# Last causal attention of a decoder: four heads abreast with keys-by-queries scores

## The diff under test

The stage `l3a` becomes a class of its own, `NarrowSelf`. Eight quads of four heads (four per batch) lie on the four groups of 32 rows. Scores with queries on partitions are still made, but VectorE takes only the masked maxima of them. TensorE transposes the negated maxima of a quad (`turn_peaks`), VectorE adds them to a spare row of the queries, and TensorE makes the scores a second time, already shifted, with keys on partitions (`shifted`). ScalarE exponentiates those from PSUM, GpSimd zeroes what lies above the diagonal in the diagonal tiles (a multiply with 0 or 1 as uint32), and TensorE weighs values that have columns of ones for the sums (`weigh`). The probabilities are no longer transposed or copied. TensorE's queue puts pairs of scores for maxima of the next two quads between shifted scores and weighting, through a ring of three banks, and the batches follow each other without a break. The zeroing of the values moves to GpSimd, and three calls that serve the taps of `l3x` move: ScalarE's curves from unit `early + 2` to `early - 2` of `l2f`, and VectorE's reciprocal from `early + 10` to unit 6 (`early` is 16).

```diff
--- before.py
+++ after.py
-                  ("spare_rows", 4), ("even_slots", 1), ("odd_slots", 1), ("eps_squared", 1)])
+                  ("spare_rows", 4), ("even_slots", 1), ("odd_slots", 1), ("eps_squared", 1),
+                  ("kept_rows", 2), ("kept_keys", P)])
...
+class NarrowSelf:
+    SLOTS = (0, 2, 1, 3)
+    SPARE = (24, 24, 24, 0)
+    WINDOW = (48, 0, 64, 16)
+    QUADS, STEPS = 4 * B, 3
+    PARTS = {"a": (0, 1), "b": (2,), "c": (3,)}
+    KEYS = (((0, 0),), ((1, 0), (3, 384)), ((2, 0),))
+    def __init__(self, c, ln, index, s):
+        self.c, self.ln, self.index, self.s = c, ln, index, s
+        self.norm = ln.use(c.x, c.h, (c.x_ready, 2 * index + 2))
+        self.q, self.q_slots = c.part(0, N), c.part(N, 4, S)
+        self.k_spare = c.part(3072, 2, N)
+        self.mask = c.part(5120, S)
+        self.out, self.expanded = c.part(5632, 2, S), c.part(6656, S)
+        self.recips = c.part(7168, 16, 4)
+        self.v = c.part(10240, NT, 384)
+        self.peaks = [c.turned_probs[:, 0, :], c.turned_probs[:, 1, :], c.bent[:, 0, :]]
+        self.scratch = c.part(7680, 4, S)
...
+    def order(self):
+        part = lambda n, p, pairs=(0, 1): [(p, n, i) for h in pairs for i in (2 * h, 2 * h + 1)] if n < self.QUADS else []
+        keys = part(0, "a") + part(0, "b") + part(0, "c") + part(1, "a") + [("turn", 0)] + part(1, "b")
+        for n in range(self.QUADS):
+            keys += part(n + 1, "c") + part(n + 2, "a", (0,)) + ([("turn", n + 1)] if n + 1 < self.QUADS else [])
+            keys += part(n + 2, "a", (1,)) + {4: [("sums", 0, 1)], 5: [("end", 0)]}.get(n, [])
+            keys += part(n + 2, "b") + {2: [("sums", 0, 0)], 4: [("spread", 0)], 6: [("sums", 1, 0)]}.get(n, [])
+        keys += [("sums", 1, 1), ("spread", 1), ("end", 1)]
+        taken, total = [], 0
+        for key in keys:
+            total += key[0] != "end"
+            taken.append(total)
+        return {key: k for k, key in enumerate(keys)}, taken
+    def slot(self, n):
+        return self.SLOTS[n % 4]
+    def version(self, n):
+        return 0 if self.slot(n) < 3 else 1
+    def peaks_of(self, n):
+        return self.peaks[(0, 1, 0, 2)[n % 4]]
+    def ring(self, key):
+        return self.c.bank[4 if key == ("end", B - 1) else self.places[key] % 3]
...
+    def probs(self, g):
+        return (self.c.probs if g % 2 == 0 else self.c.hidden)
+    def wait_free(self, pe, key):
+        k = self.places[key] - 3
+        if k >= 0:
+            if self.places.get(("end", 0)) == k:
+                pe.wait_ge(self.c.x_ready, 2 * self.index + 3)
+            else:
+                pe.wait_ge(*self.ring_taken.at(self.taken[k]))
...
+        def scores(n, part, pairs=(0, 1)):
+            if n >= self.QUADS:
+                return
+            b = n // 4
+            if part == "a" and 0 in pairs:
+                pe.wait_ge(*self.q_slots_ready.at(n + 1))
+                pe.wait_ge(*self.k_spare_ready.at(2 * b + self.version(n) + 1))
+            for i in (i for h in pairs for i in (2 * h, 2 * h + 1)):
+                self.wait_free(pe, (part, n, i))
+                if n == 0 and part == "a" and i == 2:
+                    pe.wait_ge(*self.v_taken.at(2))
+                group = slice(32 * i, 32 * i + 32)
+                for qt in self.PARTS[part]:
+                    at = P if qt == 1 else 0
+                    last = c.mm(self.ring((part, n, i))[:, at:at + (qt + 1) * P],
+                                self.q_slots[group, n % 4, qt * P:(qt + 1) * P],
+                                self.k_spare[group, self.version(n), b * S:b * S + (qt + 1) * P])
+                last.then_inc(self.ring_filled.semaphore, 1)
+        def turn_peaks(n):
+            if n >= self.QUADS:
+                return
+            self.wait_free(pe, ("turn", n))
+            self.wait_taken(pe, ("c", n, 3))
+            for t in range(TT):
+                last = c.nc.tensor.transpose(self.ring(("turn", n))[:, t * P:(t + 1) * P],
+                                             self.peaks_of(n)[:, t * P:(t + 1) * P], c.const("ident"))
+            last.then_inc(self.ring_filled.semaphore, 1)
+        def shifted(n, step):
+            b, g = n // 4, self.STEPS * n + step
+            if step == 0:
+                self.wait_taken(pe, ("turn", n))
+            if g == 0:
+                pe.wait_ge(*self.v_taken.at(4))
+                pe.wait_ge(*self.q_taken.at(2))
+                pe.wait_ge(*self.k_spare_ready.at(4))
+            for i in range(4):
+                if g:
+                    pe.wait_ge(*self.probs_ready.at(4 * (g - 1) + i + 1))
+                group = slice(32 * i, 32 * i + 32)
+                for t, at in self.KEYS[step]:
+                    last = c.mm(c.bank[3 + i][:, at:at + S - t * P],
+                                self.k_spare[group, self.version(n), b * S + t * P:b * S + (t + 1) * P],
+                                self.q_slots[group, n % 4, t * P:S])
+                last.then_inc(self.shifted_ready.semaphore, 1)
+        def weigh(n, step):
+            b, g = n // 4, self.STEPS * n + step
+            pe.wait_ge(self.probs_cut, g + 1)
+            if step == 0 and n % 2 == 0:
+                pe.wait_ge(*self.out_taken.at(n // 2))
+            for t, at in self.KEYS[step]:
+                for i in range(4):
+                    window = 96 * i + self.WINDOW[self.slot(n)]
+                    last = c.mm(c.bank[7][32 * i:32 * i + 32, t * P:S], self.v[:, b * TT + t, window:window + 32],
+                                self.probs(g)[:, i, at:at + S - t * P], start=(step == 0 and n % 2 == 0), stop=False)
+            last.then_inc(self.weighted.semaphore, 1)
...
+        scores(0, "a")
+        scores(0, "b")
+        scores(0, "c")
+        scores(1, "a")
+        turn_peaks(0)
+        scores(1, "b")
+        for n in range(self.QUADS):
+            shifted(n, 0)
+            scores(n + 1, "c", (0,))
+            if n:
+                weigh(n - 1, 2)
+            scores(n + 1, "c", (1,))
+            shifted(n, 1)
+            scores(n + 2, "a", (0,))
+            weigh(n, 0)
+            turn_peaks(n + 1)
+            scores(n + 2, "a", (1,))
+            if n == 4:
+                turn_sums(0, 1)
+            if n == 5:
+                project(0)
+            shifted(n, 2)
+            scores(n + 2, "b", (0,))
+            weigh(n, 1)
+            scores(n + 2, "b", (1,))
+            if n == 2:
+                turn_sums(0, 0)
+            if n == 4:
+                spread(0)
+            if n == 6:
+                turn_sums(1, 0)
+        weigh(self.QUADS - 1, 2)
+        turn_sums(1, 1)
+        spread(1)
+        project(1)
...
+        def exps(n, step):
+            g = self.STEPS * n + step
+            width = sum(S - t * P for t, _ in self.KEYS[step])
+            for i in range(4):
+                act.wait_ge(*self.shifted_ready.at(4 * g + i + 1))
+                if i == 0 and g >= 2:
+                    act.wait_ge(*self.weighted.at(g - 1))
+                c.nc.scalar.activation(self.probs(g)[:, i, 0:width], c.bank[3 + i][:, 0:width],
+                                       ACT.Exp).then_inc(self.probs_ready.semaphore, 1)
...
+    def fill(self, pool):
+        v = self.c.nc.gpsimd
+        pool.wait_ge(self.c.x_ready, 2 * STAGES.index("l2f") + 2)
+        v.memset(self.v, 0.0).then_inc(self.filled.semaphore, 1)
+        for peaks in self.peaks:
+            v.memset(peaks, 0.0).then_inc(self.filled.semaphore, 1)
+        pool.wait_ge(*self.filled.at(4))
+        groups = self.v.rearrange("p t (i k) -> p (t i) k", k=96)
+        v.memset(groups[:, :, 0:8], 1.0).then_inc(self.filled.semaphore, 1)
+        v.memset(groups[:, :, 32:40], 1.0).then_inc(self.filled.semaphore, 1)
+        v.memset(groups[:, :, 56:64], 1.0).then_inc(self.filled.semaphore, 1)
+        v.memset(groups[:, :, 88:96], 1.0).then_inc(self.filled.semaphore, 1)
+    def pool(self, pool):
+        c = self.c
+        for n in range(self.QUADS):
+            for step in range(self.STEPS):
+                g = self.STEPS * n + step
+                pool.wait_ge(*self.probs_ready.at(4 * g + 4))
+                for _, at in self.KEYS[step]:
+                    first = self.probs(g)[:, :, at:at + P].bitcast(U32)
+                    kept = c.const("kept_keys").bitcast(U32).unsqueeze(1).broadcast_to([P, 4, P])
+                    last = c.nc.gpsimd.tensor_tensor(first, first, kept, ALU.mult)
+                last.then_inc(self.probs_cut, 1)
...
+        def maxima(n, part, pairs=(0, 1)):
+            if n >= self.QUADS:
+                return
+            for i in (i for h in pairs for i in (2 * h, 2 * h + 1)):
+                key = (part, n, i)
+                self.wait_filled(dve, key)
+                for qt in self.PARTS[part]:
+                    at, width = P if qt == 1 else 0, (qt + 1) * P
+                    column = qt * P + 32 * i + self.SPARE[self.slot(n)]
```

(133 more changed lines are left out.)

150 lines of the change are left out of this document (144 added, 6 removed).

## The computation

```python
def _L3_attn_ref(query, key, value, in_proj_weight, out_proj_weight):
    B, T, E = query.shape          # 2, 512, 128
    H, D = (NUM_HEADS, HEAD_DIM)   # 16, 8
    projected = jnp.einsum('bte,fe->btf', query, in_proj_weight)
    packed = projected.reshape(B, T, 3, H, D).transpose(0, 3, 2, 1, 4)
    q, k, v = (packed[:, :, 0], packed[:, :, 1], packed[:, :, 2])
    q = q / jnp.sqrt(jnp.asarray(D, dtype=q.dtype))
    attention = jnp.einsum('bhtd,bhkd->bhtk', q, k)
    mask = jnp.where(qpos - kpos >= 0, 0.0, NEG_INF).astype(attention.dtype)
    activation = jax.nn.softmax(attention + mask[None, None], axis=-1)
    x = jnp.einsum('bhtk,bhkd->bhtd', activation, v)
    out = jnp.einsum('bte,fe->btf', x.transpose(0, 2, 1, 3).reshape(B, T, E), out_proj_weight)
    return out
...
    x = x + _L3_attn_ref(_layernorm(x, axis=-1), L3_attn_key, L3_attn_value, L3_attn_in_proj_weight, L3_attn_out_proj_weight)
```

## The kernel as it stood

| | |
|---|---|
| median of 3 runs (lowest, highest) | 1519.43 us (1515.25, 1521.28) |
| the profiled execution, its span | 1522.9 us, 1521.1 us |
| mean granted TensorE clock | 0.934 |
| busy: TensorE matmul, VectorE, ScalarE, GpSimd | 1400.4, 804.2, 570.6, 245.6 us |
| share of the chain that ended last: TensorE, VectorE, GpSimd, ScalarE | 84%, 6%, 2%, 1% |
| stage `l3a`: first scores of batch 0, of batch 1, next stage's first matmul | at 1060.3, 1135.1, 1210.8 us |
| `pad_values`, one memset of 128 x 4096 on VectorE | 3.47 us, from 911.6 us |

### One profiled run, no edit

One profiled execution on the slowest core, in us unless ns is written; L12 is line 12 of the kernel. 1 busy time (PEld: TensorE's weight loads), 2 busy tenths in 40 slices (PEclk: granted clock), 3 DMA queues, 4 the chain that ended last, 5 costly groups with the idle time before them and its releaser, 6 DMA issues.

```text
span 1521.1 us, 19572 instructions
## 1 busy us (share of the span) xinstructions
PE 1400.4 (92%) x7040; PEld 803.0 (53%) x7060; DVE 804.2 (53%) x2141; ACT 570.6 (38%) x1437; POOL 245.6 (16%) x283
## 2 busy tenths in 40 slices
PE   7999999799989999999899889998989983689999
PEld 4764444478854444556466535444656562445443
DVE  4753333726654633577676555335656589543533
ACT  2453222224525422256065154433756522004333
POOL 0223000305510400000000100299500012000000
PEclk9999999899978999999999798999999966789999
DMA  6000010100000010100000000000200001000010
GB/s 253 1 1 27 35 42 0 45 1 1 2 1 1 15 44 15 42 1 2 0 1 2 0 1 11 32 28 1 112 1 2 1 2 49 0 0 1 28 42 14
DMA packets 8271, 32.63 MB, mean 21 GB/s; under 512 B 1296, under 2 KB 2416, under 8 KB 7536
## 3 DMA queue, kind: packets, MB, share of 16 engines
q1 hardware_dynamic: 8176, 31.38, 5.7%
HBM read 30.59 MB, written 0.52 MB: 20 GB/s over the span
## 4 chain that ended last, share of the span: by engine, by line
PE 84%; issue 6%; DVE 6%; POOL 2%; ACT 1%; DMA 0%; POOLq 0%; SPq 0%; DVEq 0%; ACTq 0%
PE bank L211 75%; PE bank L555 6%; PE bank L744 1%; PE bank L1588 1%; PE bank L583 1%; POOL arena L1115 1%; POOL arena L2533 1%; POOL probs L2537 0%; DVE arena L373 0%; ACT hidden L613 0%; DMA early_params<-in_params_l0a 0%; DVE arena L1733 0%; DVE probs L654 0%; DVE arena L323 0%; PE bank L1620 0%
## 5 line engine op out<-in xcount | busy, mean ns | idle before, releaser
L211 PE MATMUL bank<-arena 128*128 128x96 f32 (+16 forms) x1724 | 284.6, 402 | 55.6 <-ACT probs L2476 14.4
L2091 DVE TENSOR_TENSOR arena<-arena,bank 128x512 f32<-128x512 f32 (+1 forms) x240 | 160.5, 685 | 288.6 <-PE bank L211 171.1
L211 PE MATMUL bank<-h,expert_weights 128*128 128x512 f32 (+1 forms) x536 | 264.3, 598 | 0.0
L211 PE MATMUL bank<-arena,expert_weights 128*128 128x512 f32 (+1 forms) x480 | 237.7, 593 | 1.0 <-DVE arena L2091 0.2
L211 PEld LDWEIGHTS bank<-arena 128*128 128x128 f32 (+6 forms) x1724 | 163.0, 179 | 125.2 <-issue 39.5
L211 PEld LDWEIGHTS bank<-h,expert_weights 128*128 128x128 f32 (+1 forms) x536 | 100.9, 190 | 125.3 <-issue 121.6
L211 PEld LDWEIGHTS bank<-arena,expert_weights 128*128 128x128 f32 (+1 forms) x480 | 91.0, 190 | 109.5 <-issue 96.0
L1980 ACT ACTIVATE arena<-bank 128x512 f32<-128x512 f32 (+1 forms) x112 | 66.9, 598 | 198.0 <-PE bank L211 198.0
L613 ACT ACTIVATE probs<-probs,peaks 128x128 f32<-128x128 f32 (+3 forms) x128 | 70.8, 554 | 107.0 <-DVE peaks L654 106.5
L211 PE MATMUL bank<-turned_probs,arena 128*64 128x128 f32 (+3 forms) x1024 | 90.1, 281 | 0.6 <-DVE turned_probs L778 0.4
L211 PE MATMUL bank<-scaled_h,expert_weights 128*128 128x512 f32 x168 | 85.8, 592 | 0.0
(11 more groups left out here) (303 smaller groups left out, 1981.8 us busy)
## 6 DMA issues: line engine op xcount, KB each, us to landing
expert_weights<-in_l0f_experts SPq DMA_DIRECT2D x8, 768.0 KB, 4.2
expert_weights<-in_l1f_experts SPq DMA_DIRECT2D x8, 544.0 KB, 3.5
expert_weights<-in_l2f_experts SPq DMA_DIRECT2D x8, 512.0 KB, 3.4
early_params<-in_dft SPq DMA_DIRECT2D x2, 2048.0 KB, 9.9
expert_weights<-in_l3f_experts SPq DMA_DIRECT2D x8, 512.0 KB, 3.6
early_params<-in_params_l2a SPq DMA_DIRECT2D x1, 2061.5 KB, 11.4
params_l3x<-in_params_l3x SPq DMA_DIRECT2D x1, 1288.5 KB, 13.9
early_params<-in_params_l0x SPq DMA_DIRECT2D x1, 1024.5 KB, 7.7
```

Source lines behind the costliest of these rows:

```text
L211: return self.nc.tensor.matmul(out, lhsT, rhs, start=start, stop=stop, skip_group_check=True)
L2091: v.tensor_tensor(self.slot(k), self.slot(k), other, ALU.mult).then_inc(self.hidden_ready, 1)
```

## On the chip

The edit saved 3.0% of the run time.

The kernel after the change takes 1472.65 us (median; 1471.13 to 1474.20) against 1518.18 us before (1515.25 to 1521.28): a ratio of 0.970, 95% interval 0.9676 to 0.9724, 45.5 us faster. The profiled execution has a span of 1469.3 us at a mean granted clock of 0.934, as before. The direction was forecast, the size (24 us) was not.

The account below looks back on a forecast made before the run. The prediction took TensorE to bound the kernel where the change acts. Saving 26 us of its work, less 8 and 5 for ends and waits, plus 5, 3 and 3, gave 24 us: 1495 us, range 1480 to 1511.

Parts of the forecast that it names:

- this saving of TensorE work: In the narrow self-attention stage: 93 us of TensorE work go and 67 come, 26 us saved.
- the transposes of probabilities: Removed from TensorE: 320 transposes at 0.15 us each, about 48 us.
- the old weighting: Removed from TensorE: 640 records, at 21.2 us for 300 of them, about 45 us.
- a second set of scores: Added on TensorE: 40,960 columns at the narrow cross attention's 10.9 us for 64 records of 512 columns, 27 us.
- the new weighting: Added on TensorE: 40,960 columns at the narrow cross attention's 4.3 us for 32 records, 22 us.
- shorter pieces: Added on TensorE in the new scores and weighting, because causal pieces are shorter: 9 us.
- small transposes: Added on TensorE for maxima, sums and reciprocals: 56 of 0.15 us, 9 us.
- first quad and end: In the new stage the first quad waits for VectorE's maxima and the end has a longer chain: 8 us lost.
- waits: In the new stage, on the ring of three banks and on GpSimd's cut: 5 us lost.
- the restart between batches: In the old stage, a clock of 0.74 worth 5 us and 3 of idle time, both to disappear.
- The zeroing of values off VectorE: Ahead of the expert stage, 3.5 us of zeroing moves to GpSimd, worth about 3 us.
- a slower kernel: The in-order TensorE queue idles a third of each quad at half clock: stage 40 us more, 1536 us; chance 0.05.

## Looking back

### Why the time fell by almost twice what was predicted

**The main cause.** TensorE bounded the stage before and bounds it after, and at full clock its work for four heads fell from 2 x 8.21 = 16.42 us to 11.02 us, as its timelines show. For 32 heads that is 131.4 against 88.2 us, 43.2 us less. The stretch of the heads in the traces became 40.5 us shorter (150.5 to 110.0 us), and the kernel 45.5 us faster. The forecast was 24 us, with 26 us for this saving of TensorE work.

**What was removed was sized about right.** The prediction took 48 us for the transposes of probabilities and 45 us for the old weighting. The timeline at full clock has 16 x 2.88 = 46.1 and 16 x 2.56 = 41.0 us: 87 us instead of 93.

**The step that failed: the price of what was added.** It took 27 us for a second set of scores, 22 for the new weighting, 9 for shorter pieces and 9 for small transposes, 67 us. Measured:
- Both sets of scores take 8 x 7.87 = 63.0 us; the old pairs had taken 16 x 2.77 = 44.3. The second set thus adds 18.7 us, by subtraction. With it issued twice, a plain quad grew by 2.56 us, 20.5 us for eight, and the kernel by 20.5 us with an uncertainty of 10; the heads' stretch of the one trace grew by 25.2 us. So the split between the two sets is less sure than their sum.
- The new weighting takes 8 x 2.56 = 20.5 us. Issued twice it added 2.15 us a quad, 17 us in all, and 10.5 us, with an uncertainty of 8, to the kernel's time.
- Shorter pieces cost next to nothing of their own: in the weighting, the step with pieces of 384 and 128 columns takes the 1.00 us of the step with one of 512, and the step of 256 columns 0.57 us, 0.07 more than half. This surcharge of 9 us was argued from no row.
- The small transposes are 8 x 0.59 for the maxima and 6 x 0.58 for sums and reciprocals, 8.2 us (the 56 x 0.15 us of the prediction are 8.4, taken as 9).

That is 47 us instead of 67, so 40 us come from this work instead of 26. The 9 us for short pieces and the 27 us for the second set are most of the miss. The 27 us came from a busy time of 10.9 us for 64 records in the narrow cross attention. That group is eight blocks of 8 records. Five of them took 1.1 us at full clock; one took 2.0 us at a clock of 0.52, and two took 1.68 us at full clock, in which the last weights (PEld) waited for ScalarE's exponential. Rows at full clock, a plain block of scores, one of weighting, and a block of scores with the wait:

```profile
892.44 1.10 PE L211 MATMUL bank<-arena 32*77 32x512 f32 x8
893.47 1.06 PE L211 MATMUL bank<-hidden,arena 77*32 77x512 f32 x8
...
895.05 1.68 PE L211 MATMUL bank<-arena 32*77 32x512 f32 x8
895.65 0.21 PEld L211 LDWEIGHTS bank<-arena 32*77 32x77 f32 x2 [0.28 <-ACT probs L1679]
```

Four heads of 512 columns in 1.03 us start to start are 0.50 ns a column, 20.6 us for 40,960. The Trainium skill, TensorEngine Tiling (Array Packing), "Key Properties", says that different tiles of the array can load weights and multiply in parallel. The traces agree: two heads of 512 columns in four records take 1.13 us, four heads in eight records 1.10.

**A fixed cost per block, for which the prediction had no term.** Doubling the records of a weighting raised its 1.00 us to 1.86, and halving the columns lowered it to 0.57, so 0.14 us of each block of weighting is not streaming. The old order changes form 9 times for two heads, 18 for four; the new one 7 times. At 0.14 us that is about 12 us of the 43, an estimate, since only the weighting's block was measured. The same page of the Trainium skill says under "Key Properties" that a change of tiling mode drains the engine; the 0.14 us agrees with that in kind, and no run here separates the drain from other fixed costs.

**The waits and the two ends: near enough in sum, the parts less so.** Forecast were 8 us for first quad and end, 5 for waits, and 8 back from the restart between batches, 5 us lost. With the transposes of sums and reciprocals counted as added work, as above, what the heads cost beside it went from 19.1 to 18.3 us, 0.8 us gained. In the heads TensorE waits 1.3 us for VectorE's maxima and 2.6 for GpSimd, and the restart is gone. The first 20 us run at 0.74 and 0.58 of full clock, which is 6.8 us of full clock. That this sum came out close is in part luck, since the clock there differs between executions: with only the order of two pairs of heads swapped it was 0.50 for 20 us, and the heads' stretch 118.7 us, while the kernel's time rose by 1.7 us, with an uncertainty of 7.

**Two terms around the stage.** The zeroing of values off VectorE was to bring 3 us and brought none: from `x` to the normalised `h` of the expert stage it took 10.18 us before and 10.22 after. Not forecast were 4.5 us between the expert stage and the first scores. Of these 2.3 are a copy on VectorE that took 2.40 us while GpSimd held a 4.50 us instruction, and 0.16 us after. With the taps' calls put back in the new kernel it took 2.41 us again. The Trainium skill, SBUF — State Buffer, "Who interferes with whom", says that VectorE and GpSimd share a pair of ports, that a VectorE copy can need it, and that whoever issues first holds it for a whole instruction; the copy's end at that of GpSimd's instruction agrees. The other 2.2 us are not less work: the projections ahead of the scores are 24 records in both. One is a wait of 1.00 us of TensorE for VectorE's scaled keys that is gone, and the projections took 6.5 us at a clock of 0.88 before and 5.3 us at 1.00 after.

**The moved calls.** ScalarE's curves and VectorE's reciprocal, which GpSimd needs for the filter taps of the next stage, were moved to an earlier place in the expert stage. The prediction did not price them. In the old kernel alone the moves do nothing that can be measured (ratio 0.9995, interval 0.9976 to 1.0014). In the new one they are needed: without them GpSimd ends the taps at 1083.4 us, TensorE waits 7.0 us for its first cut, and the kernel is 11.2 us slower. With them GpSimd was ready 19 us before its first cut.

**The alternation.** TensorE issues the scores for maxima in pairs of heads between other work. The prediction kept the old rate for them and had no term for the order. With the four of a part issued together the kernel was 19 us slower, as the ring of three banks filled and TensorE waited up to 0.9 us for VectorE. Which pair comes first made no difference that can be told (1.7 us; 11.06 against 11.02 us a quad).

**The other side.** The prediction gave a chance of 0.05 to a slower kernel, at 1536 us (40 us above its 1495 are 1535), in which TensorE idles a third of each quad and runs at half clock. That did not come about: in the steady quads it is busy all the time at full clock.

**What stays open.** The expert stage ahead was 3.9 us shorter in the profiled execution. Its first 10 us after the normalisation ran at 0.65 before and 1.00 after:

```profile
921.00:931.00 10.00, 10.00 (x25) 5.70 (x25) 6.64 (x20) 5.09 (x9) 0.00 (x0) 0.65 0.01 2
```

```profile
917.80:927.80 10.00, 10.00 (x31) 4.98 (x31) 6.65 (x20) 7.63 (x13) 0.00 (x0) 1.00 0.01 2
```

That stage also took 129.1 us in the old kernel with the calls moved and 129.4 in the new one with them put back, both at 1.00 in these 10 us, so neither the calls nor the zeroing is shown to be its cause. The exact share of the second set of scores, and why it grows one block and not another when it is doubled, stay open too.

### What to carry to other kernels

Price a matmul form by start-to-start times on a timeline, from blocks that ran at the clock at which the new code will run and waited for nothing, not by a group's busy time over a window that mixes clocks and waits; add nothing for short pieces unless a row shows it. Count the blocks of different form in TensorE's queue as well as the columns: a second weighting in a block already there cost 0.86 us where the first cost 1.00. When an engine gets a part in the critical loop, look at what it still owes to later stages: here GpSimd's filter taps ended 31 us earlier, counted from the end of the expert stage, which was worth nothing that can be measured to the old stage and 11 us to the new one.

### What the runs showed of the hardware that was not expected

- Two heads abreast on 32 rows each and 512 columns: 4 records in 1.13 us; four heads: 8 records in 1.10 us.
- A block of weighting of 8 records of 512 columns takes 1.00 us start to start, of 16 records 1.86 us, of 8 records of 256 columns 0.57 us: 0.14 us that grows with neither the records nor the columns.
- The clock at the start of the heads was 0.74 and 0.58 in steps of 10 us in the kernel after, and 0.80, 0.50, 0.50 and 0.67 with only two pairs of heads swapped: 6.8 against 15.3 us of full clock, in one execution each.
- GpSimd's multiply of 128 x 512 as uint32, with the second input broadcast, took 1.09 us; as fp32 with two full inputs 1.27 us.
- A 128 x 128 copy within SBUF on VectorE took 2.40 us behind a GpSimd instruction and 0.16 us otherwise.
